# Row sums of Wh for the last two groups moved to TensorE, and small changes of order

### What does this kernel compute?

```python
h = jnp.maximum(_layernorm(x, axis=-1), 0.0)          # x: 4096 x 128, f32
Wh = h @ W                                            # W: 128 x 128
s1 = Wh @ a1
s2 = Wh @ a2
e = leaky_relu(s1[:, None] + s2[None, :], 0.2)
att = softmax(where(adj > 0, e, -9e15), axis=1)       # adj: 4096 x 4096, int32
out = x + elu(att @ Wh)
```

### What was edited?

The mean of Wh over groups 6 and 7 was made on VectorE: two multiplications by `invf`, and three additions that fold the slots together, whose result one f32 matmul then summed. Now VectorE splits `invf` of these groups, scaled by 2^14, into two f16 pieces (three small instructions of 128x8), TensorE multiplies them with the f16 pieces in `Y` (8 matmuls of 258 columns into two partitions), VectorE copies the 2x258 result, and two f32 matmuls of two partitions sum and spread it. W is loaded ahead of a1 and a2. Between the matmul of `wsq` and the first turn, `keep_busy` runs 4 of its matmuls instead of 2. ScalarE computes the factors of group 0 ahead of the copy of the second turned group. Its reads of the sums of tiles 0 and 1 (`scale_sums`) come two signs earlier. VectorE's step (1, 1) is done ahead of the flag, and the loop goes from step 2 of one group to step 1 of the next.

```diff
@@ -58,6 +58,9 @@
     ROWS = 2
+    LATE = 2
+    MAX_F16 = 65472.0
@@ -122,6 +125,9 @@
         invf = sb("invf", [P, G, B], f32)
+        inv16 = sb("inv16", [P, LATE * B, 2], f16)
+        rowsum = scratch[0:2, 3 * GC:3 * GC + 2 * C]
         meanS = sb("meanS", [P, C], f32)
@@ -170,6 +176,7 @@
         PX = PT[:, 0, :]
+        p_late = PJ[0:2, 1, 0:2 * C]
@@ -216,7 +223,9 @@
         mean_summed = sem("mean_summed")
-        rows_step = sem("rows_step")
+        pieces_step = sem("pieces_step")
+        late_summed = sem("late_summed")
+        rowsum_ready = sem("rowsum_ready")
         last_mean_summed = sem("last_mean_summed")
@@ -288,10 +297,6 @@
-        def last_rows(k):
-            return prod[:, (G - 2 + k) % RING, :, 0, 0:D]
         def per_slot(a, n):
@@ -601,6 +606,14 @@
             negate_s2(7)
+            late = invf[:, G - LATE:G, :].rearrange("p g b -> p (g b)")
+            dve.wait_ge(inv_ready, G)
+            dve.tensor_scalar(late, late, 2.0 ** 14, MAX_F16, ALU.mult, ALU.min).then_inc(pieces_step, 1)
+            dve.wait_ge(pieces_step, 1)
+            dve.tensor_copy(inv16[:, :, 0], late).then_inc(pieces_step, 1)
+            dve.wait_ge(pieces_step, 2)
+            dve.tensor_tensor(inv16[:, :, 1], late, inv16[:, :, 0], ALU.subtract).then_inc(pieces_step, 1)
@@ -763,23 +776,18 @@
-                for r in range(1, GH):
+                for r in range(2, GH):
                     step(w, r, last)
                     step(w + 1, 0, False)
+                    step(w + 1, 1, False)
             masks(0, 4)
-            dve.wait_ge(y_ready, S)
-            for k in range(2):
-                dve.wait_ge(prod_ready, G - 1 + k)
-                dve.wait_ge(inv_ready, G - 1 + k)
-                dve.tensor_tensor(last_rows(k), last_rows(k), per_slot(invf[:, G - 2 + k, :], D), ALU.mult).then_inc(rows_step, 1)
             dve.wait_ge(e_ready, 1)
-            dve.wait_ge(mean_summed, G - 2)
+            dve.wait_ge(mean_summed, G - LATE)
             dve.wait_ge(half_summed, 1 + FIRST_ORDER.index((0, 1)))
@@ -792,15 +800,11 @@
             add_sums(0, 1)
-            dve.wait_ge(rows_step, 2)
-            dve.tensor_tensor(last_rows(0), last_rows(0), last_rows(1), ALU.add).then_inc(rows_step, 1)
-            for k, n in enumerate((2, 1)):
-                dve.wait_ge(rows_step, 3 + k)
-                dve.tensor_tensor(last_rows(0)[:, 0:n, :], last_rows(0)[:, 0:n, :], last_rows(0)[:, n:2 * n, :],
-                                  ALU.add).then_inc(rows_step, 1)
             code_edges(0, 6)
             choose_path()
+            dve.wait_ge(late_summed, 1)
+            dve.tensor_copy(rowsum[:, :], p_late).then_inc(rowsum_ready, 1)
             code_edges(0, 7)
@@ -809,9 +813,10 @@
             dve.wait_ge(mean_ready, 1)
-            dve.scalar_tensor_tensor(meanS[:, 0:D], PX[:, 0:D], 1.0 / N, meanS[:, 0:D], ALU.mult,
+            dve.scalar_tensor_tensor(meanS[:, 0:D], PX[:, 0:D], 2.0 ** -14 / N, meanS[:, 0:D], ALU.mult,
                                      ALU.add).then_inc(mean_ready, 1)
             dve.wait_ge(mean_ready, 2)
+            step(1, 1, False)
@@ -825,8 +830,8 @@
             with dve.Else():
-                dve.wait_ge(v_ready, GH + 2)
-                dve.wait_ge(at_ready, GH + 1)
+                dve.wait_ge(v_ready, GH + 3)
+                dve.wait_ge(at_ready, GH + 2)
                 dve.wait_ge(sums_read, 4)
@@ -898,9 +903,9 @@
         def _(act):
+            act.dma_start(W_sb[:, :], W[:, :]).then_inc(w_loaded, 16)
             for a, v in enumerate((a1, a2)):
                 act.dma_start(a_row[0:1, a * D:(a + 1) * D], v.unsqueeze(0)).then_inc(a_loaded, 16)
-            act.dma_start(W_sb[:, :], W[:, :]).then_inc(w_loaded, 16)
@@ -953,8 +958,8 @@
             normalise(1)
+            factors(0)
             store_hT(1)
-            factors(0)
             factors(1)
@@ -1012,12 +1017,12 @@
             act.wait_ge(row_stored[1], 1)
-            signs(1, 0, 10)
+            signs(1, 0, 8)
             act.wait_ge(e_ready, 1)
             scale_sums(0, 0, True)
-            signs(1, 10, 12)
+            signs(1, 8, 10)
             scale_sums(0, 1, True)
-            signs(1, 12, 24)
+            signs(1, 10, 24)
             scale_sums(0, RT, True)
@@ -1068,7 +1073,7 @@
             nc.tensor.matmul(p_ssq, ones[:, :], wsq[:, :], start=True, stop=True).then_inc(ssq_done, 1)
-            keep_busy(PJ[:, 0, :], 2)
+            keep_busy(PJ[:, 0, :], 4)
             pe.wait_ge(ident_ready, 1)
@@ -1100,6 +1105,15 @@
                 t.then_inc(mean_summed, 1)
+            def sum_late_rows():
+                pe.wait_ge(pieces_step, 3)
+                pe.wait_ge(y_ready, S)
+                for k in range(LATE * B):
+                    t = nc.tensor.matmul(p_late, inv16[:, k, :], Y[:, S - LATE * B + k, 0, :], start=k == 0,
+                                         stop=k == LATE * B - 1)
+                t.then_inc(late_summed, 1)
@@ -1204,11 +1218,14 @@
                         nc.tensor.matmul(PX[:, 0:2], ones[0:2, :], mmD[:, :], start=True, stop=True).then_inc(mm_spread, 1)
+                        sum_late_rows()
                     if first and r == R + 2:
-                        pe.wait_ge(rows_step, 5)
+                        pe.wait_ge(rowsum_ready, 1)
                         pe.wait_ge(mmB_ready, 1)
-                        nc.tensor.matmul(PX[:, 0:D], ones[:, :], last_rows(0)[:, 0, :], start=True,
-                                         stop=True).then_inc(last_mean_summed, 1)
+                        for k in range(2):
+                            t = nc.tensor.matmul(PX[:, 0:D], ones[0:2, :], rowsum[:, k * C:k * C + D], start=k == 0,
+                                                 stop=k == 1)
+                        t.then_inc(last_mean_summed, 1)
                     if not ((first or last) and r + 1 == GH):
```

### What does the profiler show before the change?

The page is one execution under the profiler, slowest core; times in us unless marked ns, Lnnn a source line. Parts: engine busy times, 40 slices in busy tenths (PEclk is TensorE's granted clock), DMA queues, the critical chain, the costliest instruction groups (busy, mean ns, idle before and its releaser), DMA issues.

```text
span 276.4 us, 6634 instructions
## 1 busy us (share of the span) xinstructions
PE 265.9 (96%) x2303; PEld 231.5 (84%) x2303; DVE 246.1 (89%) x501; ACT 192.5 (70%) x335; POOL 43.5 (16%) x68
## 2 busy tenths in 40 slices
PE   7999999899899999999999999999999999999991
PEld 5888988788788888888888888888888888888880
DVE  4799999999799999987999789978997899789983
ACT  2589997997999877787778777877787778001020
POOL 4389992110000100010001000100010000100000
PEclk9999999999999999999999999999999999999997
DMA  7999808089988897888788868898888878100100
GB/s 216 418 437 429 339 0 306 0 302 420 413 311 321 331 376 285 322 337 289 285 311 337 299 273 303 308 337 303 289 318 330 301 249 330 81 2 0 40 19 26
DMA packets 7527, 73.19 MB, mean 265 GB/s; under 512 B 903, under 2 KB 1557, under 8 KB 3029
## 3 DMA queue, kind: packets, MB, share of 16 engines
q1 hardware_dynamic: 6624, 69.47, 66.7%
q0 software_dynamic: 736, 3.42, 3.2%
q10 hardware_dynamic: 148, 0.07, 0.1%
HBM read 70.85 MB, written 2.11 MB: 264 GB/s over the span
## 4 chain that ended last, share of the span: by engine, by line
PE 81%; DVE 10%; issue 4%; DMA 2%; ACT 1%; DVEq 1%; ACTq 0%
PE PR L1131 18%; PE TP L1127 18%; PE PB L1131 18%; PE PA L1127 17%; DVE V L452 3%; DVE BT L460 2%; DMA BT<-in_W 2%; PE PB L1100 2%; PE TP L1091 2%; PE TP L1090 2%; PE PJ L1111 1%; PE PT L1111 1%; DVE V L464 1%; PE PA L1122 1%; PE PJ L1062 1%
## 5 line engine op out<-in xcount | busy, mean ns | idle before, releaser
L920 ACT ACTIVATE T_mem<-s1row,s (+1 forms) x248 | 156.2, 710 | 2.7 <-issue 2.3
L1127 PE MATMUL PA<-Y,V 128*128 128x258 f16 x512 | 115.4, 272 | 1.8 <-issue 1.0
L1131 PE MATMUL PB<-Y,BT 128*128 128x258 f16 x512 | 115.5, 273 | 0.0
L1127 PE MATMUL TP<-Y,V 128*128 128x258 f16 x512 | 113.7, 272 | 0.0
L1131 PE MATMUL PR<-Y,BT 128*128 128x258 f16 x512 | 113.6, 273 | 0.0
L452 DVE TENSOR_SCALAR V<-adj_sb 128x2048 uint8<-128x2048 int32 x64 | 78.8, 1231 | 12.9 <-PE PR L1131 8.8
L1127 PEld LDWEIGHTS PA<-Y,V 128*128 128x128 fp8e4 x512 | 50.1, 98 | 9.6 <-issue 2.3
L1127 PEld LDWEIGHTS TP<-Y,V 128*128 128x128 fp8e4 x512 | 50.1, 98 | 7.4 <-issue 0.2
L1131 PEld LDWEIGHTS PB<-Y,BT 128*128 128x128 fp8e4 x512 | 49.5, 97 | 7.5
L1131 PEld LDWEIGHTS PR<-Y,BT 128*128 128x128 fp8e4 x512 | 49.5, 97 | 7.5
L460 DVE TENSOR_TENSOR BT<-V,T_mem 128x512 int32<-128x512 int32 x62 | 42.8, 691 | 1.7 <-ACT T_mem L920 1.5
(11 more groups left out here) (131 smaller groups left out, 187.5 us busy)
## 6 DMA issues: line engine op xcount, KB each, us to landing
adj_sb<-in_adjT SPq DMA_DIRECT2D x30, 2048.0 KB, 7.8
adj_sb<-in_adjT SPq DMA_DIRECT2D x4, 1024.0 KB, 10.2
x_sb<-in_x SPq DMA_DIRECT2D x8, 256.0 KB, 4.8
out<-scratch POOLq DMA_DIRECT2D x7, 256.0 KB, 3.1
s1row<-s_rows POOLq DMA_DIRECT2D x1, 1536.0 KB, 10.7
out<-scratch SPq DMA_DIRECT2D x4, 64.0 KB, 2.2
BT<-in_W ACTq DMA_DIRECT2D x1, 64.0 KB, 4.5
BT<-in_a ACTq DMA_DIRECT2D x2, 0.5 KB
```

Of the source, the lines that this page charges most:

```text
L920: act.activation(T8[:, (w + 1) % 2, s, :], s1row[:, bass.ds(w * GC, GC)], ACT.Sign, bias=s12[:, s, 1:2]).then_inc(signs_ready, count)
L1127: return nc.tensor.matmul(PA[b % 2][:, 0:2 * C], fp8_slot(V, r, s % HS), Y[:, s, 0, :], start=s == 0, stop=s == S - 1)
L1131: return nc.tensor.matmul(PB[b % 2][:, 0:2 * C], fp8_slot(BT, r, s % HS), Y[:, s, 1, :], start=s == 0 and not beside, stop=s == S - 1)
```

### How long did it take before?

| | |
|---|---|
| median of 3 executions | 277.33 us (276.87 to 277.87) |
| the profiled execution's own time | 278.07 us |
| its span in the profile | 276.4 us |
| TensorE busy | 265.9 us (96%) |
| VectorE busy | 246.1 us (89%) |
| ScalarE busy | 192.5 us (70%) |
| GpSimd busy | 43.5 us (16%) |
| mean granted clock of TensorE | 0.993 |

### What was expected?

The prediction took TensorE to bound the kernel from about 38 us on. Its terms, -1.0 - 0.8 + 1.1 + 0.5 = -0.2 us, gave 277.1 us, with a range of 275.9 to 278.4 us.

### Faster or slower?

Slower: a run takes 0.78% more time than it did.

The kernel with the change takes 279.48 us (median of 6, 278.67 to 279.64) against 277.10 us (median of 6, 276.68 to 277.87): a ratio of 1.0078, 95% interval 1.0059 to 1.0098. It is 2.4 us slower.

What follows compares the result with a forecast made beforehand.

Steps and rivals of the forecast that it cites:

- its two holes: TensorE's idle times at 50 to 54 us and 70 to 74 us: 1.0 us and 0.8 us expected back.
- The hole ahead of the third tile: TensorE between 50 and 54 us, waiting for `add_sums` of tile 0 behind two VectorE multiplications: about 1.0 us expected back.
- the one before 73.6 us, on the way into the loop: TensorE between 70 and 74 us; with VectorE's mask ahead of the flag, 0.8 us expected back.
- The new work on TensorE costs 1.1 us: On TensorE's own path: 8 matmuls cost 0.9 us and a second small f32 matmul about 0.2 us.
- The head loses 0.5 us: Ahead of the sums: more `keep_busy` (4 such instructions took 0.85 to 1.06 us), load order and factors together lose 0.5 us.
- the load order: In the head: an earlier W saves at most 0.27 us ahead of the `wsq` matmul; a1 and a2 come later, unpriced.
- the way to the other side: In the head: a1 and a2 land late, and with longer `keep_busy` it moves 1.5 us or more; about 278.3 us.
- The factors ahead of the copy help VectorE, not TensorE: In the head: computing the factors ahead of ScalarE's copy was claimed to help VectorE, not TensorE; no size of its own.

### Why was the prediction wrong?

The prediction was 277.1 us with a range up to 278.4 us; the kernel takes 279.48 us, 2.4 us more than before. The main cause is the head, all of the work ahead of the sums: with its three edits undone and the rest of the change kept, the kernel took 277.05 us, as fast as before (277.19 us). In the traces the first sum (TensorE's first matmul of `Y` under a mask) starts at 40.58 us instead of 38.31 us, 2.27 us later, in two parts of about the same size: 1.14 us ahead of the second projection (TensorE's first matmuls from `Wext` into `PJ`), from W being loaded ahead of a1 and a2 and from the longer `keep_busy`, and 1.13 us in the stretch from there to the first sum, from ScalarE computing the factors of group 0 ahead of its copy. With one edit undone at a time, the median fell by 0.8 us (a1 and a2 loaded first again), 0.4 us (`keep_busy` short again) and 1.2 us (factors behind the copy again), and the first sum started 1.33, 0.38 and 0.96 us earlier. Only the last of these times is clear of the spread of the change (278.67 to 279.64 us), so which edit cost most is not settled.

Point by point:

- *TensorE is the bound from 38 us on, and its two holes will close.* Right. The hole ahead of the third tile shrank from 1.03 us to 0.20 us, 0.8 us where 1.0 us was expected, and the one before 73.6 us, on the way into the loop, went, 0.8 us as expected.
- *The new work on TensorE costs 1.1 us.* Nearly right. From the third tile's first half to the last read of sums the time grew from 216.47 to 216.94 us, although the hole of 0.8 us had gone from it: 1.3 us of new work. For the part behind the head the prediction's terms add up to 0.7 us won. By the traces it was 0.27 us, and with the head undone the median was only 0.14 us lower, within the noise.
- *The head loses 0.5 us.* For the part ahead of the second projection the mechanism was right (TensorE needs a1 and a2 first; `keep_busy` delays the turn), the size was not: the second projection started 1.14 us later. The prediction weighed the load order as a saving of up to 0.27 us against a lateness without a number. a1 and a2 came 0.92 us later (they were used at 4.45 us instead of 3.53 us), and TensorE's instructions ran at twice their later length until 10.2 us. With the old load order and the longer `keep_busy` that ended by 8.3 us, and the second projection started at 12.47 us instead of 13.80 us. The prediction had named late loads as the way to the other side, with the head 1.5 us later and a time of 278.3 us; loads and `keep_busy` cost 1.1 us at the second projection, and they were not the whole loss.
- *The factors ahead of the copy help VectorE, not TensorE.* This is the step that failed: a term put at nothing was worth 1.13 us. They did let VectorE start its first scaling of rows (`Wh` times the factors of a group) 0.7 us earlier against the second projection, of which 0.35 us were left at the second scaling. But that moved VectorE's instructions against GpSimd's between 17 and 33 us: one small product took 0.52 us instead of 0.13 us, one mask code 1.67 us instead of 1.20 us, four signs 2.92 us instead of 2.08 us, and VectorE lost 1.46 us. ScalarE waited for VectorE (0.90 us behind the signs, where it was 0.19 us), and TensorE for ScalarE's copies (1.03 us ahead of the last projection, where it was 0.50 us, and a new 0.61 us at 25 us). The stretch from the second projection to the sums was 26.78 to 26.79 us in all three kernels with the factors ahead and 25.65 to 25.67 us in all three with them behind. TensorE is busy for almost all of the 20 us between 14 and 34 us in the kernel before (19.96 us), but so is VectorE (19.53 us), and it had no room for delays.

That it is the meeting of VectorE and GpSimd, and not ScalarE's order by itself, is shown by a pair of kernels in which GpSimd, in place of its subtractions, only wrote zeros: there the order with the factors ahead had the shorter stretch, by 1.16 us. VectorE, whose long instructions were fewer in this order, took 0.81 us less from its second to its sixth scaling of rows, and the second came 0.36 us earlier. In these kernels a mask code that met four writes of zeros from its first moment took 2.16 us, their 1.08 us and as much again, where it takes 1.20 us alone. The Trainium skill, page "SBUF — State Buffer", section "Who interferes with whom", says that an instruction of VectorE in a two-port mode waits for any GpSimd instruction that holds the port pair they share, and one with two SBUF inputs only for one that reads SBUF. The traces agree: beside writes of zeros the mask step with two inputs took 0.67 us, where it takes 0.69 us with GpSimd idle, and the one-input mask code was held up; beside subtractions, which read, the same mask step took up to 1.11 us, and the small product of 0.13 us up to 0.65 us. Which of the two engines is held up depends on small differences in their starts; no run had all collisions taken away, so what the stretch would be without any stays open.

### What carries over to other kernels?

Where two engines that hold each other up are both nearly full, an instruction made ready earlier is not a gain by itself: compare the lengths of identical instructions in the two traces, not only the idle times, as a collision shows up as a longer instruction and not as a wait. Before a large load is moved ahead of small ones, look which of them the first engine in the chain needs first. An engine that is busy in 96% of the span can still be paced by another in the few microseconds where a small shift costs; price an edit of the head by the start of the first bound stage, and test such edits one at a time.

### What did the runs show of the hardware?

- Collisions of VectorE and GpSimd are steep and repeat closely: ahead of the sums the mask code of 128x2048 elements took 1.20 to 2.16 us, and the product of 128x8 elements 0.13 to 0.65 us, by its start against GpSimd. The stretch they belong to was the same within 0.02 us in the three kernels of either order, though their heads differed by up to 1.35 us.
- The two loads of 0.5 KB (a1 and a2) were used at 3.49 to 3.69 us when issued from 0.87 us on, and at 4.45 to 4.64 us when issued from 1.33 us on, behind 64 KB: 0.8 to 1.15 us later for an issue 0.45 us later.
- The granted clock is shown as 1.00 from the start on, but four instructions of 128 columns took 0.85 to 0.86 us, start to start, in the first 8 to 10 us, and 0.44 us later: the lower and the higher of TensorE's two levels, 1.2 and 2.4 GHz. Only the lengths show TensorE at its lower level. With the longer `keep_busy` and a1 and a2 loaded first the higher level was there by 8.3 us; with the short one and the same loads it came near 9.8 us in the kernel before and near 10.5 us in the one with the three edits of the head undone; with a1 and a2 loaded last, a hole of 0.9 us ahead of 4.45 us and the longer `keep_busy`, near 10 us. What sets this moment was not tried.
